# Key stack as two fp32r products, and reciprocals of the sums through DRAM

**Trace summary.** One profiled execution on the slowest core, in us unless ns is written; L12 is line 12 of the kernel. 1 busy time (PEld: TensorE's weight loads), 2 busy tenths in 40 slices (PEclk: granted clock), 3 DMA queues, 4 the chain that ended last, 5 costly groups with the idle time before them and its releaser, 6 DMA issues. The chain is left out here.

```text
span 2749.2 us, 49153 instructions
## 1 busy us (share of the span) xinstructions
PE 2387.1 (87%) x15468; PEld 1773.6 (65%) x15468; DVE 1555.4 (57%) x3654; ACT 1339.7 (49%) x3213; POOL 1281.7 (47%) x1353
## 2 busy tenths in 40 slices
PE   4699999687599999579999999999979985999993
PEld 2343333454499999556666666666657755999993
DVE  3678888566355555356665665665525653555551
ACT  1367777122255555345655655656611213655551
POOL 0100000277377888723333333333304573778885
PEclk8789999888799999889999999999989987999997
DMA  3223332143578787621111111111134435787875
GB/s 92 63 84 114 119 120 91 73 148 129 161 158 176 164 181 165 124 87 53 46 53 54 46 53 54 46 53 56 53 134 158 159 128 146 180 171 167 178 163 103
DMA packets 214983, 309.34 MB, mean 113 GB/s; under 512 B 19646, under 2 KB 170130, under 8 KB 214680
## 3 DMA queue, kind: packets, MB, share of 16 engines
q1 hardware_dynamic: 144872, 177.44, 20.6%
q0 software_dynamic: 69808, 127.64, 20.5%
q10 hardware_dynamic: 128, 2.10, 0.2%
HBM read 133.84 MB, written 157.19 MB: 106 GB/s over the span
## 5 line engine op out<-in xcount | busy, mean ns | idle before, releaser
L1529 POOL TENSOR_SCALAR hb_pr<-hb_pr,hb_rec 128x128 f32<-128x128 f32 (+3 forms) x512 | 262.6, 529 | 426.3 <-DVE hb_rec L1721 426.3
L1672 ACT ACTIVATE hb_pr<-hb_p_s,hb_nmax 128x128 f32<-128x128 f32 (+3 forms) x512 | 265.5, 525 | 221.8 <-DVE hb_nmax L1717 221.8
L1377 POOL DMA_INDIRECT token_rows<-eb_y,eb_token x160 | 260.4, 1628 | 88.2 <-issue 47.7
L1377 POOL DMA_INDIRECT token_rows<-ea_y,ea_token x160 | 260.3, 1627 | 88.3 <-issue 48.6
L1717 DVE TENSOR_REDUCE hb_nmax<-hb_p_s 128x2 f32<-128x256 f32 (+3 forms) x256 | 204.4, 820 | 12.3 <-PE hb_p_s L1595 6.0
L1608 PE MATMUL hb_p_t<-k_ident,hb_pr 128*128 128x128 f32 x1280 | 178.8, 279 | 28.2 <-POOL hb_pr L1529 20.7
L751 DVE TENSOR_REDUCE ha_nmax<-ha_p_s 128x1 f32<-128x512 f32 x256 | 174.9, 690 | 46.6 <-PE ha_p_s L613 40.0
L689 ACT ACTIVATE ha_pt<-ha_p_t 128x512 f32<-128x512 f32 x256 | 146.5, 598 | 84.8 <-PE ha_p_t L629 82.8
L1608 PEld LDWEIGHTS hb_p_t<-k_ident,hb_pr 128*128 128x128 f32 x1280 | 141.1, 141 | 70.1 <-issue 30.8
L558 POOL DMA_DIRECT2D expert_in<-ha_blank x32 | 28.1, 877 | 332.1 <-ACT ha_pt L689 321.6
L1620 PE MATMUL hb_p_o<-hb_pt,hb_v 128*64 128x512 f32 (+3 forms) x1024 | 151.9, 439 | 0.8 <-ACT hb_pt L1690 0.8
(11 more groups left out here) (387 smaller groups left out, 6543.0 us busy)
## 6 DMA issues: line engine op xcount, KB each, us to landing
ea_w<-in_L_ffn_w SPq DMA_DIRECT2D x96, 256.0 KB
eb_w<-in_L_ffn_w SPq DMA_DIRECT2D x96, 256.0 KB
expert_in<-ha_blank POOLq DMA_DIRECT2D x32, 722.5 KB, 4.8
ea_xin<-expert_in SPq DMA_DIRECT2D x32, 722.5 KB
expert_in<-hb_blank POOLq DMA_DIRECT2D x32, 722.5 KB, 4.7
eb_xin<-expert_in SPq DMA_DIRECT2D x32, 722.5 KB
heads_b_out<-hb_o SPq DMA_DIRECT2D x64, 256.0 KB, 2.0
mb_oT<-heads_b_out SPq DMA_DIRECT2D x8, 2048.0 KB, 9.1
```

Of the source, the lines that this page charges most:

```text
L1377: eng.indirect_dma_start(T["xs"], bass.IndirectOffsetOnAxis(ap=token[x.p][:, i:i + 1], axis=0), y[x.p % 2][:, i, :], None, bounds_check=TO ...
L1529: ins = eng.tensor_scalar(pr[x.p % 2][:, h, part], pr[x.p % 2][:, h, part], rec[:, t, h:h + 1], 1.0, ALU.mult, ALU.mult)
L1672: ins = eng.activation(pr[x.p % 2][:, h, part], p_s[t % 2][:, h, 0:(t + 1) * P], ACT.Exp, bias=nmax[:, t, h:h + 1], accum_out=sums[:, t, h ...
```

**Starting point.**

| what | before |
|---|---|
| median of the timed runs | 2754.93 us |
| the profiled execution, and its span | 2750.83 us, 2749.2 us |
| TensorE, VectorE, ScalarE, GpSimd busy over the span | 87%, 57%, 49%, 47% |
| preparation of the first attention | about 45 to 120 us |
| the first attention's heads | about 120 to 495 us |
| key product L604, 128 instructions (two for each head) | 72.7 us |
| reciprocals L734, 64 of 128 columns | 59.6 us, 939 ns each |
| maxima L751, 256 | 174.9 us, 690 ns each |
| high part of the key stack L676 (ScalarE), its low part L746 (VectorE) | 591 ns, 739 ns each |
| copy of the keys' source L446 in the preparation | 0.42 us each |

**Computes.**

```
x = x + attention_a(layernorm(x))      # the change is here
x = x + moe(layernorm(x))              # 32 experts, top 4
x = x + attention_b(layernorm(x))
x = x + moe(layernorm(x))

def attention_a(h):                    # 8 heads, d_k 128, latents of 32, rotary part of 32
    c_q, c_kv = h @ W_DQ + b_DQ, h @ W_DKV + b_DKV
    q = [c_q @ W_UQ + b_UQ, c_q @ W_QR + b_QR]
    k = [c_kv @ W_UK + b_UK, h @ W_KR + b_KR]      # the last part is shared by all heads
    attn = softmax(q @ k.T / sqrt(160))
    return (attn @ (c_kv @ W_UV + b_UV)) @ W_O + b_O
```

**Change tried.** The key stack's source gets 128 rows: 64 rows of its fp32r high part and 64 of the remainder. The stacked weights are split in the same way: one fp32r product takes the weights' high part against both halves, a second one the weights' low part against the high half, with zeros in its other 64 rows. The bias leaves the product and is added by ScalarE and VectorE when they make the two parts of the key stack. Each group's four rows of sums are stored to DRAM, read back over 128 partitions (16 numbers each), inverted in one instruction, stored again, and read back over 32 partitions for each head. The values' tile loses its columns of ones, which become a tile of their own. The blank stores move from GpSimd's queue to SyncE's. The pipeline is one slot deeper.

```diff
@@ setup_a
+            for a in (0, KD):
+                load(C.wkk[:, :, a:a + DC], T["W_DKV"].rearrange("(k p) n -> p k n", p=P))
+                load(C.wkk[:, :, a + DC:a + KD], T["W_KR"].rearrange("(k p) n -> p k n", p=P))
+                load(C.bias_kk[a:a + DC, :], column("b_DKV"))
+                load(C.bias_kk[a + DC:a + KD, :], column("b_KR"))
...
-            chain.did(eng.memset(C.wkk[:, :, DC + DR:KKW], 0.0))
-            chain.did(eng.memset(C.bias_kk[DC + DR:KKW, :], 1.0))
+            chain.did(eng.memset(C.lo_kk[0:KD, :], 0.0))
+            chain.did(eng.memset(C.lo_kk[KD:P, :], -1.0))
...
+            eng.memset(C.gt_low[KD:P, :, :].bitcast(F32), 0.0)
+            eng.memset(gt[KD:KKW, :, ROW_M:ROW_M + 2], 1.0).then_inc(one_row, 1)
+            eng.tensor_copy(C.gt_high[0:KD, :, :], gt[0:KD, :, :]).then_inc(one_row, 1)
+            eng.wait_ge(one_row, 4)
+            eng.tensor_copy(C.gt_high[KD:P, :, :], C.gt_high[0:KD, :, :].bitcast(F32))
+            eng.tensor_tensor(C.gt_low[0:KD, :, :], gt[0:KD, :, :], C.gt_high[0:KD, :, :].bitcast(F32), ALU.subtract)
+            eng.wait_ge(bias_psum, 1)
+            eng.tensor_copy(C.bias_k[:], pqr[:, 0, 0:HA]).then_inc(one_row, 1)
+            eng.wait_ge(one_row, 5)
+            eng.tensor_scalar(C.bias_k_lo[:], C.bias_k[:], C.lo_k[:, 0:1], None, ALU.mult)
...
+            eng.wait_ge(one_row, 3)
+            for h in range(HA):
+                ins = eng.matmul(pqr[:, 0, h:h + 1], gt[:, h, :], C.ident[0:KKW, KD:KKW], start=True, stop=True)
+            ins.then_inc(bias_psum, 1)
@@ prepare_a: VectorE, then ScalarE
-                    eng.wait_ge(kk_ready, x.n + 1)
-                    eng.tensor_scalar(L.kk[:, x.n, :], kk[:], 1.0, None, ALU.mult)
+                    eng.wait_ge(kk_high, x.n + 1)
+                    eng.scalar_tensor_tensor(L.kk[:, x.n, :], khi[:].bitcast(F32), C.lo_kk[:, 0:1], kk[:], ALU.mult, ALU.add)
...
+                eng.wait_ge(kk_ready, b + 1)
+                eng.activation(khi[:], kk[:], ACT.Copy).then_inc(kk_high, 1)
@@ heads_a
-    SHIFT, WEIGH, COPY, NORM = 5, 6, 6, 10
+    SHIFT, WEIGH = 5, 6
+    COPY, FETCH, INVERT, SPREAD, NORM = 9, 10, 11, 12, 14
     with ExitStack() as stack:
...
-        kk = [sp.sb(f"kk{i}", [KKW, S]) for i in range(2)]
-        vt = [sp.sb(f"vt{i}", [P, QT, 2 * DC]) for i in range(2)]
+        kk = [sp.sb(f"kk{i}", [P, S], F32R) for i in range(2)]
+        vt = [sp.sb(f"vt{i}", [P, QT, DC]) for i in range(2)]
...
-        khi = [sp.sb(f"khi{i}", [P, S], F32R) for i in range(2)]
+        klo = sp.sb("klo", [P, S], F32R)
...
         mrow = [sp.sb(f"mrow{i}", [P, QT, P // QT], F32R) for i in range(RK)]
         pt = [sp.sb(f"pt{i}", [P, FOUR, S]) for i in range(2)]
-        sums = [sp.sb(f"sums{i}", [P, S]) for i in range(2)]
+        sums = sp.sb("sums", [P, S])
+        rec = sp.sb("rec", [P, FOUR * S // P])
+        spread = sp.sb("spread", [P, S])
+        ones = sp.sb("ones", [P, DC])
...
-        @block.gpsimd
-        def _(eng):
-            blank_rows(eng, blank, blank_ready)
-            eng.dma_start(T["xs"][TOKENS:TOKENS + CAP, :].rearrange("(i p) d -> p i d", p=P), blank[:, :, 0:D]).then_inc(blank_stored, 16)
-            with eng.Fori(0, E) as e:
-                wait_apart(eng, C, exp_done, e * (NA // E) * QT)
-                eng.dma_start(T["xe"].rearrange("(e i p) d -> e p i d", i=CT, p=P)[e], blank[:]).then_inc(blank_stored, 16)
-            eng.wait_ge(blank_stored, 16 * (E + 1))
-
...
+        @block.gpsimd
+        def _(eng):
+            blank_rows(eng, blank, blank_ready)
+
...
+                    wait_apart(eng, C, values_done, b * HA - HA)
+                    eng.dma_start(vt[c][:], L.vt[:, b, :, :]).then_inc(vt_loaded[c], 16)
+                wait_apart(eng, C, t_psum, four(x) * 16 - 19 + h % FOUR)
...
+            eng.wait_ge(blank_ready, 2)
+            eng.dma_start(T["xs"][TOKENS:TOKENS + CAP, :].rearrange("(i p) d -> p i d", p=P), blank[:, :, 0:D]).then_inc(blank_stored, 16)
...
+            def fetched(x):
+                wait_apart(eng, C, sums_ready, four(x) + 1)
+                eng.dma_start(T["sums"][four(x)], sums[0:P:DC, :]).then_inc(sums_stored, 16)
+                wait_apart(eng, C, sums_stored, four(x) * 16 + 16)
+                wait_apart(eng, C, rec_done, four(x))
+                wait_apart(eng, C, recs_stored, four(x) * 16)
+                eng.dma_start(rec[:], T["sums"].rearrange("f h (r c) -> f (h r) c", r=DC)[four(x)]).then_inc(sums_fetched, 16)
+
+            def spread_over(x):
+                wait_apart(eng, C, rec_done, four(x) + 1)
+                eng.dma_start(T["recs"].rearrange("f h (r c) -> f (h r) c", r=DC)[four(x)], rec[:]).then_inc(recs_stored, 16)
+                wait_apart(eng, C, recs_stored, four(x) * 16 + 16)
+                wait_apart(eng, C, u_done, four(x))
+                for h in range(FOUR):
+                    eng.dma_start(spread[h * DC:(h + 1) * DC, :], T["recs"][four(x), h:h + 1, :].to_broadcast([DC, S])).then_inc(recs_spread, 16)
+
+            def slot(u, item):
+                if x := item(0):
+                    loads(x)
+                    if x.p % 2 == 0:
+                        eng.dma_start(T["xe"].rearrange("(e i p) d -> e p i d", i=CT, p=P)[x.turn * (R // 2) + x.p // 2], blank[:]).then_inc(blank_stored, 16)
+                if (x := item(FETCH)) and u % FOUR == FETCH % FOUR:
+                    fetched(x)
+                if (x := item(SPREAD)) and u % FOUR == SPREAD % FOUR:
+                    spread_over(x)
+
+            pipeline(eng, NA, R, NORM, slot)
...
-                eng.matmul(p_k[:], C.gt[:, x.p % HA, :], kk[c][:], start=True, stop=True).then_inc(k_psum, 1)
+                eng.matmul(p_k[:], C.gt_high[:, x.p % HA, :], kk[c][:], start=True, stop=False)
+                eng.matmul(p_k[:], C.gt_low[:, x.p % HA, :], kk[c][:], start=False, stop=True).then_inc(k_psum, 1)
...
-            def key_high(x):
+            def key_lower(x):
                 eng.wait_ge(k_psum, x.n + 1)
-                wait(eng, kst_ready, x.n - 1)
-                eng.activation(khi[x.p % 2][:], p_k[:], ACT.Copy).then_inc(khi_ready, 1)
+                eng.activation(klo[:], p_k[:], ACT.Identity, scale=C.lo_k[:, 0:1], bias=C.bias_k_lo[:, x.p % HA:x.p % HA + 1]).then_inc(klo_ready, 1)
...
-                eng.activation(sums[i][:], p_sum[:], ACT.Copy).then_inc(sums_ready, 1)
+                wait(eng, sums_stored, four(x) * 16)
+                eng.activation(sums[:], p_sum[:], ACT.Copy).then_inc(sums_ready, 1)
...
-                if to_copy and w == QT - 1:
-                    copied(to_copy)
+                if (x := item(COPY)) and u % FOUR == COPY % FOUR:
+                    copied(x)
...
-            def reciprocals(x, part):
-
-                if part == 0:
-                    eng.wait_ge(sums_ready, four(x) + 1)
-                columns = slice(part * P, (part + 1) * P)
-                part_sums = sums[x.p // FOUR % 2][:, columns]
-                eng.reciprocal(part_sums, part_sums).then_inc(rec_done, 1)
+            def reciprocals(x):
+                wait_apart(eng, C, sums_fetched, four(x) * 16 + 16)
+                eng.reciprocal(rec[:], rec[:]).then_inc(rec_done, 1)
 
             def normalised(x):
                 i = x.p // FOUR % 2
                 eng.wait_ge(o_copied, four(x) + 1)
-                eng.wait_ge(rec_done, four(x) * QT + QT)
-                eng.tensor_tensor(L.ut[:, x.turn * 2 + x.p // HA, i, :], o[i][:], sums[i][:], ALU.mult).then_inc(u_done, 1)
+                wait_apart(eng, C, recs_spread, four(x) * 64 + 64)
+                eng.tensor_tensor(L.ut[:, x.turn * 2 + x.p // HA, i, :], o[i][:], spread[:], ALU.mult).then_inc(u_done, 1)
 
             def key_parts(x):
 
-                eng.wait_ge(khi_ready, x.n + 1)
+                eng.wait_ge(klo_ready, x.n + 1)
                 wait(eng, t_psum, four(x) * 16 + (x.p % FOUR - 19))
-                eng.scalar_tensor_tensor(kst[x.p % RB][:], khi[x.p % 2][:].bitcast(F32), C.lo_k[:, 0:1], p_k[:],
-                                         ALU.mult, ALU.add).then_inc(kst_ready, 1)
+                eng.scalar_tensor_tensor(kst[x.p % RB][:], p_k[:], C.bias_k[:, x.p % HA:x.p % HA + 1], klo[:].bitcast(F32),
+                                         ALU.add, ALU.add).then_inc(kst_ready, 1)
 
...
-                if to_norm:
-                    reciprocals(to_norm, part)
+                if (x := item(INVERT)) and u % FOUR == INVERT % FOUR:
+                    reciprocals(x)
...
-                if to_norm and part == FOUR - 1:
-                    normalised(to_norm)
-
-            pipeline(eng, NA, R, NORM + FOUR - 1, slot)
+                if (x := item(NORM)) and u % FOUR == NORM % FOUR:
+                    normalised(x)
```

More of the change, by code:

```diff
@@ L35 @@
 SCALE_A = float(DKA + DR) ** -0.5
-KKW = DC + DR + 1
+KD = DC + DR
+KKW = KD + 1
 ROW_KB, ROW_M = 96, 98
@@ L221, in setup_a @@
 def setup_a(nc, keep, C, T):
-    C.gt = keep.sb("gt", [KKW, HA, P])
```

(91 more changed lines are left out.)

2 lines of the change are left out of this document (removed).

**After the run.** The kernel needs nearly the same time, 0.35% more.

The kernel got slower: 2767.04 us (median of 15 runs, 2759.76 to 2769.57) against 2755.39 us, a ratio of 1.0035 with a 95% interval of 1.0026 to 1.0044. Its profiled execution has a span of 2766.1 us.

What follows compares the result with a forecast made beforehand. The prediction took TensorE, busy all the time at full granted clock, as the bound of the first attention's heads. Terms -13 - 5 + 5 + 5 + 4 + 3 = -1 us gave 2754 us, likely between 2739 and 2771.

Steps and rivals of the forecast that it cites:

- 0.2 us saved per slot, 13 us over 64 slots: First attention's head slots: scores to scores over the key product falls from 1.32 to 1.12 us, saving 13 us.
- VectorE's freed time buys nothing: First attention's heads: reciprocals leaving VectorE, 0.94 us in each slot of about 5.36 us, mostly buy idle time.
- Shorter slots at half clock, 5 us: First slots, granted clock 0.50: the key product step takes twice as long, so 5 us more saved for six slots.
- Setup, +5 us: Setup: four more loads, about six VectorE passes over the stacked weights and eight small matmuls cost 5 us, an estimate.
- Preparation, +4 us: Preparation: per batch a second ScalarE pass and 0.3 us more of VectorE cost 4 us over eight batches.
- Start, +3 us: Start: SyncE waits for the filled blank tile and stores 655 KB before the first key load, costing 3 us.
- End, +5 us: After the last sums: four transfers of 2.0 us and a small reciprocal replace four reciprocals (3.39 us), costing 5 us.
- Round trips through DRAM inside the slots, at no cost: Steady part: transfers ride the blank stores' queue (landing in 4.8 us), expected inside their one or two slots.
- late transfers in each group: Sums or reciprocals a slot late stall the maxima about 1.3 us in each of 16 groups; kernel near 2775 us.

**Why the prediction was wrong.**

The prediction was 2754 us, no change, from gains of 18 us and costs of 17. The kernel took 2767.04 us instead of 2755.39, 12 us more: within the range of 2739 to 2771 us, but clearly slower, which was not the forecast.

**The main cause.** In the traces the change adds 22 us around the first attention's heads (setup 4.9, preparation 7.1, start 3.4, drain 0.4, end 6.0) and gets 7.4 us back, since at full clock the cheaper key product saves nothing. There the slot is held by a loop over two engines. TensorE makes the last scores product in front of the key product. VectorE takes the maximum over it (0.69 us) and prepares a row of maxima in two small instructions. TensorE then turns this row in the small product `p_m`, and everything behind `p_m` follows in program order, up to the next last scores product. With only `p_m` moved two products back in the changed kernel, a slot fell from 5.37 to 4.96 us and the kernel took 2738.24 us instead of 2767.04.

**The step that failed: "0.2 us saved per slot, 13 us over 64 slots".** The two fp32r products were even cheaper than counted: from scores to scores over the key product 1.32 us became 0.94. That this would reach the slot's length was wrong: at full clock the slot went from 5.39 to 5.37 us in the mean, about 1 us over all of them. The prediction took TensorE for the bound because it was busy in all of 50 us, and put the wait in front of `p_m` at nothing. But the last scores product started 1.58 or 1.59 us ahead of `p_m` in the kernel before and in the changed kernel alike, which is the way over VectorE. Before, the key product filled that way almost exactly (`p_m` came 0.26 us behind the product in front of it); after, TensorE waited in it (0.65 us). Leaving out the second of the two key products as well left the slot at 5.37 us. With `p_m` two products later in both kernels, the fp32r key products did save 0.27 us a slot. Moving `p_m` also changes which products are neighbours, and in the kernel before, where the slot fell by 0.16 us, the wait seen in front of `p_m` was only 0.03 us, so what share of the 0.16 us was the loop's is open; that the loop took the saving in the changed kernel does not hang on it.

The Trainium skill, Perfetto Trace Analysis, Identifying the Most-Contended Engine, calls the busy share of matmuls no good measure of how close a kernel is to the engine's limit, as they are pipelined; here the trace agrees, since with 50.00 of 50 us busy moving one product still cut the slot by 0.16 us. The Trainium skill, TensorE: Matmul & The Clock Gate, Step-by-step: what each phase is for, says that matmuls stay in program order and only weight loads are pulled ahead; the trace agrees: in the changed kernel TensorE stood idle for 0.25 us or more in front of `p_m`, and no product behind `p_m` started in that time.

**VectorE's freed time buys nothing.** Held. With only the reciprocals taken through DRAM and the blank stores moved, VectorE's busy time fell from 44.26 to 36.76 of 50 us, and the slots stayed at 5.36 us.

**Shorter slots at half clock, 5 us.** The size was met, and in part by luck. The first eight slots took 36.8 us for 42.0. The stated working, 0.2 us doubled for six slots, gives 2.4 us and not 5 on top of the 13. Measured were 3.3 us over the first five slots (20.4 for 23.7), and slots 2 to 4, 4.05 us long, were held by the same loop again. 1.9 us more came over the next two slots, in which the granted clock rose: in the seventh slot before (156.6 us) and already in the sixth after (164.8 us). The rest of the 7.4 us, about 2 us, lies in two longer slots of the kernel before, 6.48 and 6.59 us, which took 5.46 and 5.43 us in the kernel with only the new key products; what made them long was not tested.

**Setup, +5 us** (more loads, passes over the stacked weights, small products). Held, 4.9 us, and 4.4 us with only the new weights and key products.

**Preparation, +4 us** (a second ScalarE pass and 0.3 us more of VectorE for each sequence). Mis-sized: +7.1 us. A sequence takes 9.44 us for 8.56. VectorE's own 0.3 us more were counted (0.75 for 0.41 us), and too little for ScalarE's new pass. VectorE, in program order, now waits 0.45 us for the high part that this pass makes (0.63 us), where before it went on without waiting. These two make 0.79 of the 0.88 us. TensorE's products were not the limit: in the middle sequences they were done 0.6 us or more before VectorE took them up.

**Start, +3 us** (SyncE stores the blank tile before the first key load). Held, 3.4 us, of which 2.9 are there with only the reciprocals through DRAM and the blank stores on SyncE's queue.

**End, +5 us** (four transfers and a small reciprocal for four reciprocals). Slightly small: +6.0 us. The first three transfers took 1.6 to 2.0 us each, as counted, but the fourth step is four issues, 3.6 us.

**Round trips through DRAM inside the slots, at no cost.** Held: VectorE waited for no fetched sums or reciprocals in the steady part. The way in which the prediction had the kernel end slower, late transfers in each group, did not happen; it ended slower because the gain was missing (about 11 us of the 18) and the costs were 5 us larger.

**What to carry to other kernels.**

Before a saving on the busiest engine is counted, look for the first instruction behind it that waits for another engine, and measure the way from what that engine works on to this instruction: if that distance equals the engine's own work in between, the saving ends there. Here the distance was 1.59 us with the dear product and with the cheap one. Moving the waiting instruction two places back in program order was worth 12 us in the kernel before and 29 us in the changed one, while the change alone cost 12. Work added on one engine in each round is also paid on the engine that waits for it in order: the preparation paid 0.45 us of waiting for ScalarE's pass beside VectorE's own 0.34 us.

**What the runs showed of the hardware.**

At full clock, fp32r products of 98 to 128 rows and 512 columns that stood behind one another started 0.23 to 0.24 us apart. Behind the small `p_m` (128 columns) the next two starts came after 0.16 and 0.29 us, and a group of products with 32 columns of weights each (`p_o` or `p_sum`) started 0.32 to 0.33 us after the scores product in front of it. These three distances were the same with a wait of 0.03 us in front of `p_m` and with one of 0.25 us or more.

ScalarE's pass over a 128x512 tile in PSUM took 0.59 us as a plain copy and 0.77 us with scale and bias as columns of SBUF:

```profile
L724 ACT ACTIVATE ha_klo<-ha_p_k,a_bias_k_lo,a_lo_k x64: 772/774/778, 138.7 to 470.1; 128x512 fp32r<-128x512 f32 x64
```

That row gives the least, median and largest duration in ns. The Trainium skill, ScalarE: Activation LUTs, What ACT_TABLE_LOAD costs, has about 93 ns for each such pointer operand. For two of them that is 186 ns by estimate, and the traces agree with 183 (774 less the 591 of the plain copy in the kernel before).
